# Output projection read straight from eight PSUM banks, weights rounded to bf16 on the chip, and waits carried by the instructions that need them

## The chip, the cores and the metric

The kernel runs on one Trainium2 chip. All 8 cores run the same program on different data: the input has 32 sequences of 2048 tokens with 1024 features, and each core gets 4 sequences and a full copy of the weights. Nothing is exchanged between cores. The metric is the device time of the slowest core in microseconds (us). On each core five engines work side by side, each through its own list of instructions in order: TensorE (PE, matmuls into PSUM), VectorE (DVE), ScalarE (ACT), GpSimd (POOL, which here touches SBUF alone) and SyncE (SP, which here only issues transfers).

## The reference, cut to what matters

One sandwich layer: banded attention and then a feed-forward block, each between two layernorms, each added to its input.

```python
x = x + layernorm(attn(layernorm(x)))     # attn: 16 heads of 64, window 512, rope
x = x + layernorm(ffn(layernorm(x)))
# attn
q = rope(h @ Wq.T + bq); k = rope(h @ Wk.T + bk); v = h @ Wv.T + bv
o = banded_softmax(q k^T / 8) v           # query block n sees blocks n-1 and n, 512 keys back
return o @ Wo.T + bo
# ffn, x_prev is x moved down by one token
xr = mu_r * x + (1 - mu_r) * x_prev;  xk = mu_k * x + (1 - mu_k) * x_prev
return sigmoid(xr @ Wr.T) * (square(relu(xk @ Wk.T)) @ Wv.T)
```

All is float32 outside; the kernel multiplies in bf16. The seven weights are 1024 x 1024, 4 MB each in float32 and 2 MB in bf16.

## The kernel before, in words

The work goes in 16 iterations of one block of 512 tokens (4 blocks per sequence). The feed-forward of a block runs one iteration late: the attention of block `it` is interleaved with the feed-forward of block `it - 1`, and after the last iteration the last feed-forward runs alone. An iteration, as PE goes through it, has four stages:

1. **V and rope.** `v_group`, 8 groups of 8 matmuls for V, each into one bank of `pj0`/`pj1`, moved out by ACT (L345, `vx`). Then `rope_pair` for p = 0..3: a query pair into `sA` and a key pair into `sB`, each 2 halves of 8 matmuls. DVE multiplies each half by the cosine and sine tables (L372, 4 of these per pair, into the two buffer pairs of `rsc`), POOL adds or subtracts the products (L379, 2 per pair, into `qT`, `kT`).
2. **Attention with feed-forward groups in between.** `scores`, the exponential on ACT (L426), the mask on DVE (L438, L446), `attend` (L463) and 24 `ffn_group`s. Each head pair ends with a transposing DMA from `ao` into `axh`.
3. **Output projection.** `wo_tile`, 4 token tiles of two groups of 8 matmuls into `pj0`/`pj1`. DVE adds the bias while it moves them out (L572, `oa`). Then, tile by tile, `o_chain`: statistics of the layernorm on DVE (L290 to L292: two halves, one merge), the reciprocal root on POOL (L293, L294), minus mean times that root on DVE (L298, `nm`), normalization on ACT (L591), the addition of the input `xs` on POOL (L593, `ys`), a store of `ys` to a DRAM scratch `yst`, the statistics of the second layernorm, ACT's normalization into `ht` (L607), and a transposing DMA of `ht` into `axh`. `xs`, `oa`, `ys` and `ht` have two slots each, so tile 2 uses the slots of tile 0 and tile 3 those of tile 1.
4. **Mixing with the previous token.** `mix` for 8 feature chunks: POOL takes the difference of neighbouring columns of `axh` (L632, `dx`), DVE makes `xr` and `xk` from it (L636). The first needs all four transposes of stage 3. The feed-forward of the next iteration reads `xr` and `xk`.

Stages 3 and 4 of one iteration overlap with stage 1 of the next on the other engines.

The order on each engine is written out by the program: code runs once in Python, `od.at(time, fn)` puts a step on an agenda, `od.step` moves a nominal clock forward, and each step appends instructions to the engines' lists. The nominal times settle only the order. `Sched.emit` turns tokens into semaphore waits: one `wait_ge` instruction per semaphore ahead of the instruction (L59).

All transfers but the first weight conversions are issued by SP in list order. The weights come to the kernel in float32. At the start POOL issues seven DMAs from DRAM to DRAM that round them to bf16 (L207, `wv_bf` and so on). From there three ring slots of 2 MB in SBUF are filled over and over, in the order wv, wq, wk, wr, wk2, wv2, wo: a slot is loaded again when the last matmul that reads it is done (`free_weight`). `load_x` loads tiles of `x` both for the first layernorm (`ln1_tile`) and, in stage 3, for the addition.

## Time and profile before

| what | value |
|---|---|
| three timed runs | 3160.61, 3161.99, 3252.86 us; median 3161.99 us |
| profiled execution | 3162.49 us, span of its slowest core 3159.6 us (core 0) |
| spans of the 8 cores | 3126.3 to 3159.6 us |
| busy share | PE 69%, DVE 51%, ACT 31%, POOL 31% |
| DMA | 504.48 MB, mean 160 GB/s |
| first matmul | 174.61 us after the span's start |
| start of the output projection, first and last iteration | 299.72 and 3041.07 us, 182.8 us per iteration |

The profile is one execution, seen by the hardware profiler on the slowest core. The page has the busy time of each engine, the span in 40 slices, the DMA queues, the chain of work that ended last, and the costliest groups of instructions. The trace behind it can be asked for the instructions of one engine in order of time, with the idle time ahead of each and what ended it.

### The profile page before, as it was taken

Reading aid. Unit: us, or ns where it says so; the run is one execution under the profiler, and the core shown is the slowest. Engines: PE = TensorE matmul, PEld = TensorE weight load, DVE = VectorE, ACT = ScalarE, POOL = GpSimd, SP = SyncE. Lnnn points to the kernel's source line nnn. Section 1 sums busy time; section 2 is a strip of 40 time slices with the busy share of each in tenths; the row PEclk is TensorE's granted clock in tenths of the full one; section 3 lists DMA queues with packets and bytes.
Section 4 is the critical chain, followed back from the end, with each engine's and each line's share of the span. In section 5 each row is a group of like instructions: output and inputs, shape, how many; then the busy total and the mean of one; then the engine's idle time right before and its main releaser. Section 6 shows DMA issues by size and latency. Waiting matters only on the chain.

```text
span 3159.6 us, 40297 instructions; the slowest of 8 cores (3126.3 to 3159.6 us)
## 1 busy us (share of the span) xinstructions
PE 2183.5 (69%) x13222; PEld 943.3 (30%) x13456; DVE 1605.2 (51%) x2952; ACT 965.5 (31%) x1121; POOL 975.1 (31%) x1051
## 2 busy tenths in 40 slices
PE   0064686767877677787867678686877768687765
PEld 0022232332323233232323233242333324233322
DVE  0044555455654546555554556555555555545454
ACT  0012251432414133241612224161532225152331
POOL 0031414233241423324142332514233241414332
PEclk9996898898988889898988989898988889898987
DMA  9944365563646646354654636465564645556352
GB/s 107 162 120 121 120 181 188 144 198 125 181 134 182 190 138 204 132 175 144 186 183 142 213 124 189 130 189 182 147 207 133 194 136 171 173 165 203 111 191 71
DMA packets 287212, 504.48 MB, mean 160 GB/s; under 512 B 214624, under 2 KB 214752, under 8 KB 272224
## 3 DMA queue, kind: packets, MB, share of 16 engines
q1 hardware_dynamic: 286448, 487.22, 50.4%
q0 software_dynamic: 560, 14.68, 4.2%
q8 instruction: 111, 1.82, 0.2%
q14 instruction: 93, 0.76, 0.1%
HBM read 399.07 MB, written 81.79 MB: 152 GB/s over the span
## 4 chain that ended last, share of the span: by engine, by line
PE 24%; DMA 23%; DVE 15%; POOL 15%; issue 9%; another core or an unknown queue 5%; SPq 4%; ACT 3%; DVEq 0%; POOLq 0%; ACTq 0%
DMA xs<-x 15%; PE pj L278 14%; DVE rsc L372 5%; DMA axh<-ht 5%; POOL ys L593 4%; PE av L463 3%; POOL qT L379 3%; DVE xk L636 3%; DMA ys<-yst 3%; PE sB L278 2%; POOL dx L632 2%; POOL ys L549 2%; SPq L180 2%; PE sA L278 2%
## 5 line engine op out<-in xcount | busy, mean ns | idle before, releaser
L426 ACT ACTIVATE P<-sA,neg 128x1024 bf16<-128x1024 f32 (+2 forms) x304 | 310.7, 1022 | 813.3 <-PE sA L419 813.2
L278 PE MATMUL pj<-ring,xr 128*128 128x512 bf16 x1940 | 513.6, 410 | 51.3 <-DVE xr L636 35.5
L278 PE MATMUL pj<-ring,hfm 128*128 128x512 bf16 x1006 | 288.7, 448 | 331.8 <-DMA hfm<-ht 177.5
L293 POOL TENSOR_SCALAR mv<-mv 128x1 f32<-128x1 f32 x256 | 58.0, 226 | 1305.2 <-DVE mv L292 993.1
L278 PE MATMUL pj<-ring,axh 128*128 128x512 bf16 x1002 | 265.4, 420 | 144.9 <-DVE oa L572 110.9
L426 ACT ACTIVATE P<-sB,neg 128x1024 bf16<-128x1024 f32 (+1 forms) x304 | 324.7, 1068 | 98.1 <-PE sB L419 97.8
L278 PE MATMUL sB<-hfm,ring 128*128 128x512 bf16 x1008 | 270.7, 426 | 117.3 <-DVE rsc L372 115.7
L463 PE MATMUL av<-vx,P 128*128 128x65 bf16 x4480 | 194.6, 200 | 179.7 <-DVE P L446 179.7
L278 PEld LDWEIGHTS pj<-ring,xr 128*128 128x128 bf16 x2048 | 193.1, 103 | 305.4 <-issue 142.2
L278 PE MATMUL sA<-hfm,ring 128*128 128x512 bf16 x1001 | 241.6, 393 | 32.5 <-DVE rsc L372 31.3
L278 PEld LDWEIGHTS pj<-ring,hfm 128*128 128x128 bf16 x1024 | 109.8, 111 | 510.2 <-issue 437.8
L278 PE MATMUL pj<-xk,ring 128*128 128x512 bf16 x978 | 240.1, 386 | 5.4 <-issue 4.3
L463 PEld LDWEIGHTS av<-vx,P 128*128 128x128 bf16 x4480 | 167.2, 102 | 242.7 <-issue 234.3
L636 DVE SCALAR_TENSOR_TENSOR xr<-dx,murs,axh 128x512 bf16<-128x512 bf16 x128 | 116.6, 911 | 236.6 <-POOL dx L632 236.6
L591 ACT ACTIVATE oa<-oa,nm,rs 128x1024 f32<-128x1024 f32 x64 | 79.2, 1237 | 487.6 <-DVE nm L298 487.6
L379 POOL TENSOR_TENSOR qT<-rsc 128x512 bf16<-128x512 f32 x128 | 159.3, 1264 | 175.2 <-DVE rsc L372 175.2
L379 POOL TENSOR_TENSOR kT<-rsc 128x512 bf16<-128x512 f32 x128 | 159.3, 1266 | 148.7 <-DVE rsc L372 148.7
L593 POOL TENSOR_TENSOR ys<-oa,xs 128x1024 f32<-128x1024 f32 x64 | 150.1, 2346 | 173.3 <-ACT oa L591 81.5
L549 POOL TENSOR_TENSOR ys<-oa,ys 128x1024 f32<-128x1024 f32 x64 | 150.1, 2345 | 163.3 <-DMA ys<-yst 124.8
L278 PEld LDWEIGHTS pj<-ring,axh 128*128 128x128 bf16 x1024 | 104.8, 106 | 305.3 <-issue 226.6
L632 POOL TENSOR_TENSOR dx<-axh 128x512 bf16<-128x512 bf16 x128 | 145.2, 1145 | 148.8 <-DMA axh<-ht 113.2
L278 PEld LDWEIGHTS sB<-hfm,ring 128*128 128x128 bf16 x1024 | 107.2, 107 | 276.7 <-issue 189.3
(53 smaller groups left out, 2579.0 us busy)
## 6 DMA issues: line engine op xcount, KB each, us to landing
ring<-wv_bf SPq DMA_DIRECT2D x32, 2048.0 KB, 13.0
ring<-wk_bf SPq DMA_DIRECT2D x32, 2048.0 KB, 9.8
xs<-x SPq DMA_DIRECT2D x128, 512.0 KB, 5.4
ring<-wq_bf SPq DMA_DIRECT2D x16, 2048.0 KB, 10.6
ring<-wo_bf SPq DMA_DIRECT2D x16, 2048.0 KB, 9.4
yst<-ys SPq DMA_DIRECT2D x64, 512.0 KB, 4.4
...
ys<-yst SPq DMA_DIRECT2D x64, 512.0 KB, 5.8
```

The lines of the kernel that those rows point to most:

```text
L180: return sch.op("sync", lambda e: e.dma_start(out=o, in_=i), waits, stream, 16)
L278: tok = mm(lambda e, a=a, b=b, i=i: e.matmul(dst, a, b, start=(i == 0), stop=(i == n - 1)), ws, tok=(i == n - 1))
L293: t3 = pool(lambda e: e.tensor_scalar(mv[k][:, 1:2], mv[k][:, 1:2], eps, None, ALU.add), [t2])
L372: t = dve(lambda e, slot=slot, tab=tabs[q2], src=src, bcol=bcol: e.scalar_tensor_tensor(rsc[:, BS * slot:BS * (slot + 1)], src, bcol, tab[ ...
L379: lambda e, q2=q2, op=op, md=md, dst=dst: e.tensor_tensor(dst[:, BS * md:BS * (md + 1)], rsc[:, BS * 2 * q2:BS * (2 * q2 + 1)], rsc[:, BS ...
L426: t = act(lambda e: e.activation(out=view(buf, BS * s + lo, [[2560, 2], [1, BS - lo]]), in_=view(bankt, lo, [[BS, 2], [1, BS - lo]]), func ...
L463: tm = mm(lambda e, qt=qt, sl=sl, vs=vs, c=c, i=i, last=last: e.matmul(av[hd][:, 65 * qt:65 * (qt + 1)], buf[:, 2560 * hd + BS * sl + 128 ...
L549: tz = pool(lambda e: e.tensor_tensor(ys[sl][:, :], oa[sl][:, :], ys[sl][:, :], ALU.add), [tn, ty])
L591: t6 = act(lambda e: e.activation(out=oa[sl][:, :], in_=oa[sl][:, :], func=AF.Identity, scale=rs[k][:, :], bias=nm[k][:, :]), [t5])
L593: t7 = pool(lambda e: e.tensor_tensor(ys[sl][:, :], oa[sl][:, :], xs[sl][:, :], ALU.add), [t6, tx_res[tj], free.take("y%d" % sl), y_read[sl]])
L632: t1 = pool(lambda e: e.tensor_tensor(dx[sl][:, :], axh[:, PITCH * c + 16:PITCH * c + 528], axh[:, PITCH * c + 15:PITCH * c + 527], ALU.su ...
L636: tk[c] = dve(lambda e, dst=dst, mu=mu: e.scalar_tensor_tensor(dst[:, BS * c:BS * (c + 1)], dx[sl][:, :], mu[:, c:c + 1], axh[:, PITCH * c ...
```

## The change

- **Waits.** On all engines but PE the last of an instruction's waits is set on the instruction itself; further ones stay instructions of their own.
- **Weights.** The seven DRAM-to-DRAM conversions are gone. SP loads the float32 weights in 56 chunks of 512 KB into six staging areas (the space of `xr`, `xk`, `tr`), DVE (wv, wq, wk), ACT (wo, wr, wv2) and POOL (wk2) round them. The first 24 chunks go straight into the three ring slots and each slot is then stored to its `_bf` scratch; the other 32 go through quarters of `kT[1]` into the scratch. Matmuls of the first iteration wait chunk by chunk.
- **Banks.** The 8 PSUM banks get names. V's 8 groups take one bank each. Rope frees `sA` and `sB` by halves.
- **Output projection.** `wo_tile` writes tile `tj` into banks 2 tj and 2 tj + 1; the bias enters as a first matmul of 2 rows (`ones2`, `bohl`: its high and low bf16 parts). `o_chain` takes the statistics from PSUM; DVE adds PSUM times the root to `xs` into `ys` (two halves, no subtraction of the mean, to which the second layernorm is blind). `s2` issues ACT's `ht` and then a pass of ACT that adds `nm` to `ys`, and the store to `yst` follows that pass; a `ys` slot is given back by the store.
- **Mixing.** `xr` and `xk` are formed from the current column and `mu - 1`; the agenda times of several steps are others.

```diff
@@ Sched.emit
-            for k, v in need.items():
+            waited.update(need)
+            need = list(need.items())
+            own = need[-1:] if eng_name != "tensor" else []
+            for k, v in need[:len(need) - len(own)]:
                 eng.wait_ge(semh[k], v)
-                waited[k] = v
             inst = fn(eng)
+            for k, v in own:
+                inst.wait_op(semh[k], v, "sem-ge")
@@ weights
-    for n in wnames:
-        t_wc[n] = sch.op("gpsimd", lambda e, n=n: e.dma_start(
-            out=wbf[n].rearrange("p (a b) -> p a b", a=4), in_=wdram[n].rearrange("p (a b) -> p a b", a=4)),
...
+    def load_chunk(n, c):
+        i = conv[0]
+        conv[0] += 1
+        sl = i % 6
+        t = dma("g%d" % sl, stage[sl], wdram[n][:, D * c:D * (c + 1)], [t_stage[sl]])
+        return i, sl, t
+
+    def cast_chunk(n, c, eng, ld):
+        i, sl, t = ld
+        if n in ("wv", "wq", "wk"):
+            dst = ring[wnames.index(n)][:, D * c:D * (c + 1)]
+            after = []
+        else:
+            dst = kT[1][:, D * (i % 4):D * (i % 4 + 1)]
+            after = [t_half[i % 4]]
...
+        t_stage[sl] = tc
+        chunk_tok.setdefault(n, []).append(tc)
+        if n in ("wv", "wq", "wk"):
+            if c == 7:
+                k = wnames.index(n)
+                t_put[k] = dma("wc" + n, wbf[n][:, :], ring[k][:, :], [tc])
+                wc_all[n].append(t_put[k])
+        else:
+            t_half[i % 4] = dma("u%d" % (i % 4), wbf[n][:, D * c:D * (c + 1)], dst, [tc])
+            wc_all[n].append(t_half[i % 4])
@@ v_group
-        bk = bank()
+        bk = ALL_BANKS[g]
@@ wo_tile
-            tm = group(pj[bk][:, :],
...
+        banks = ALL_BANKS[2 * tj:2 * tj + 2]
+            dst = BANK[banks[hh]]
+            mm(lambda e, dst=dst, hh=hh: e.matmul(dst, ones2[:, :], bohl[:, BS * hh:BS * (hh + 1)],
+                                                  start=True, stop=False),
+               [free.take(banks[hh]), t_bob[0], t_one2])
...
-            t = dve(lambda e, bk=bk, hh=hh: e.tensor_tensor(
-                oa[sl][:, BS * hh:BS * (hh + 1)], pj[bk][:, :], bob[:, BS * hh:BS * (hh + 1)], ALU.add),
-                [tm, oa_t[0], t_bob[0]])
@@ o_chain
+        k, t2, t4 = ln_stats([BANK[banks[0]], BANK[banks[1]]], toks, EPS)
...
             t5 = neg_mean_rstd(k, t2, t4)
-            t6 = act(lambda e: e.activation(out=oa[sl][:, :], in_=oa[sl][:, :], func=AF.Identity,
-                                            scale=rs[k][:, :], bias=nm[k][:, :]), [t5])
-            t7 = pool(lambda e: e.tensor_tensor(ys[sl][:, :], oa[sl][:, :], xs[sl][:, :], ALU.add),
-                      [t6, tx_res[tj], free.take("y%d" % sl), y_read[sl]])
+            ty = free.take("y%d" % sl)
+            for hh in range(2):
+                t7 = dve(lambda e, hh=hh: e.scalar_tensor_tensor(
+                    ys[sl][:, BS * hh:BS * (hh + 1)], BANK[banks[hh]], rs[k][:, :],
+                    xs[sl][:, BS * hh:BS * (hh + 1)], ALU.mult, ALU.add), [tx_res[tj], ty, t4])
+                free.give(banks[hh], t7)
...
-            yst_tok[(it, tj)] = dma("y%d" % sl, yst[it % 2, r0:r0 + 128, :], ys[sl][:, :], [t7])
+            k2, u2, u4 = ln_stats([ys[sl][:, 0:BS], ys[sl][:, BS:D]], [t7, t7], EPS)

             def s2():
...
+                u5 = neg_mean_rstd(k2, u2, u4)
+                u6 = act(lambda e: e.activation(out=ht[sl][:, :], in_=ys[sl][:, :], func=AF.Identity,
+                                                scale=rs[k2][:, :], bias=nm[k2][:, :]),
+                         [u5, free.take("ht%d" % sl)])
+                u7 = act(lambda e: e.activation(out=ys[sl][:, :], in_=ys[sl][:, :], func=AF.Identity,
+                                                bias=nm[k][:, :]), [t5])
+                r0 = 128 * tj
+                yst_tok[(it, tj)] = dma("y%d" % sl, yst[it % 2, r0:r0 + 128, :], ys[sl][:, :], [u7])
+                free.give("y%d" % sl, yst_tok[(it, tj)])
@@ mix
-                            od.at(od.now + 4.0 + 2.0 * c, lambda c=c: mix(it, c))
+                    od.at(od.now + 7.0 + 2.5 * c, lambda c=c: mix(it, c))
...
-        for dst, mu, tk in ((xr, mus[0], xr_tok), (xk, mus[1], xk_tok)):
+        for dst, mu, tk in ((xr, mum[0], xr_tok), (xk, mum[1], xk_tok)):
...
-                axh[:, PITCH * c + 15:PITCH * c + 527], ALU.mult, ALU.add), [t1])
+                axh[:, PITCH * c + 16:PITCH * c + 528], ALU.mult, ALU.add), [t1, t_mum])
```

Three places where the lists change. First **VectorE in the output projection of an iteration with a full window**: before, between the second layernorm's statistics of the tiles (`nm0`, `nm1`, `nm3`, `nm5` are the first layernorm of tiles 0 to 3; `nm2`, `nm4`, `nm6`, `nm7` the second).

```order
L572 TENSOR_TENSOR oa0<-pj0,bob 128x512 [waits cT,cG]
L298 TENSOR_SCALAR nm1<-mv1,rs1 128x1 [waits cV,cG]
L290 BN_STATS stt2<-ys0 128x6
L291 BN_STATS stt2<-ys0 128x6
L292 BN_AGGR mv2<-stt2 128x2 [waits cV]
L572 TENSOR_TENSOR oa0<-pj1,bob 128x512 [waits cT]
L290 BN_STATS stt3<-oa0 128x6 [waits cV]
L291 BN_STATS stt3<-oa0 128x6
L292 BN_AGGR mv3<-stt3 128x2 [waits cV]
```

The change, from tile 1 on to tile 2 (`sB` holds tile 1, `av0`/`av1` tile 2; `x1`, `y0` and so on are the semaphores of the `xs` and `ys` slots):

```order
L371 TENSOR_SCALAR nm2<-mv2,rs2 128x1 [waits cV,cG]
L665 SCALAR_TENSOR_TENSOR ys1<-sB,rs2,xs1 128x512 [waits x1,y1]
L665 SCALAR_TENSOR_TENSOR ys1<-sB,rs2,xs1 128x512
L364 BN_STATS stt3<-ys1 128x6 [waits cV]
L364 BN_STATS stt3<-ys1 128x6
L365 BN_AGGR mv3<-stt3 128x2 [waits cV]
L371 TENSOR_SCALAR nm1<-mv1,rs1 128x1
L364 BN_STATS stt4<-av0 128x6 [waits cT]
L364 BN_STATS stt4<-av1 128x6 [waits cT]
L365 BN_AGGR mv4<-stt4 128x2 [waits cV]
L371 TENSOR_SCALAR nm4<-mv4,rs4 128x1 [waits cV,cG]
L665 SCALAR_TENSOR_TENSOR ys0<-av0,rs4,xs0 128x512 [waits x0,y0]
```

The addition into `ys` now stands on DVE. That of tile 2 waits for `y0`, the transfers of the slot that tile 0 used, and the `nm1` that ACT needs for tile 0 stands behind all of tile 1's work.

Second **ScalarE at the same place**: before,

```order
L591 ACTIVATE oa0<-oa0,nm0,rs0 128x1024 [waits cV]
L591 ACTIVATE oa1<-oa1,nm1,rs1 128x1024 [waits cV]
L607 ACTIVATE ht0<-ys0,nm2,rs2 128x1024 [waits cV,h0]
L591 ACTIVATE oa0<-oa0,nm3,rs3 128x1024 [waits cV]
L607 ACTIVATE ht1<-ys1,nm4,rs4 128x1024 [waits cV,h1]
L345 CAST vx1<-pj0 128x8x64 [waits cT]
L591 ACTIVATE oa1<-oa1,nm5,rs5 128x1024 [waits cV]
L345 CAST vx1<-pj1 128x8x64 [waits cT]
L607 ACTIVATE ht0<-ys0,nm6,rs6 128x1024 [waits cV,h0]
L345 CAST vx1<-pj0 128x8x64 [waits cT]
L345 CAST vx1<-pj1 128x8x64 [waits cT]
L607 ACTIVATE ht1<-ys1,nm7,rs7 128x1024 [waits cV,h1]
```

and the change:

```order
L676 ACTIVATE ht0<-ys0,nm1,rs1 128x1024 [waits cV,h0]
L680 ACTIVATE ys0<-ys0,nm0 128x1024
L676 ACTIVATE ht1<-ys1,nm3,rs3 128x1024 [waits cV,h1]
L680 ACTIVATE ys1<-ys1,nm2 128x1024
L418 CAST vx0<-sA 128x8x64 [waits cT]
L676 ACTIVATE ht0<-ys0,nm5,rs5 128x1024 [waits cV,h0]
L680 ACTIVATE ys0<-ys0,nm4 128x1024
L418 CAST vx0<-sA 128x8x64 [waits cT]
L418 CAST vx0<-sB 128x8x64 [waits cT]
L676 ACTIVATE ht1<-ys1,nm7,rs7 128x1024 [waits cV,h1]
L680 ACTIVATE ys1<-ys1,nm6 128x1024
L418 CAST vx0<-sB 128x8x64 [waits cT]
```

ACT's pass over `oa` ahead of the addition is gone; a pass over `ys` stands behind each `ht`, and the evictions of V (`vx`) stand behind these pairs.

Third **SyncE at the same place**: before,

```order
L180 DMA xs0<-x 128x1024 [waits cG]
L180 DMA yst<-ys0 128x1024
L180 DMA xs1<-x 128x1024 [waits cG]
L180 DMA yst<-ys1 128x1024
L180 DMA yst<-ys0 128x1024 [waits cG]
L180 DMA ring0<-wk_bf 128x8192 [waits cT]
L183 DMA_TRANSPOSE axh<-ht0 128x8x128 [waits cS]
L183 DMA_TRANSPOSE axh<-ht1 128x8x128 [waits cS]
L180 DMA yst<-ys1 128x1024 [waits cG]
L183 DMA_TRANSPOSE axh<-ht0 128x8x128 [waits cS]
L183 DMA_TRANSPOSE axh<-ht1 128x8x128 [waits cS]
```

and the change:

```order
L193 DMA xs0<-x 128x1024 [waits cV]
L193 DMA xs1<-x 128x1024 [waits cV]
L193 DMA yst<-ys0 128x1024 [waits cS]
L193 DMA yst<-ys1 128x1024 [waits cS]
L193 DMA ring2<-wk_bf 128x8192 [waits cT]
L196 DMA_TRANSPOSE axh<-ht1 128x8x128
L196 DMA_TRANSPOSE axh<-ht0 128x8x128
L193 DMA yst<-ys0 128x1024 [waits cS]
L196 DMA_TRANSPOSE axh<-ht0 128x8x128
L193 DMA yst<-ys1 128x1024 [waits cS]
L196 DMA_TRANSPOSE axh<-ht1 128x8x128
```

The stores to `yst` now wait for ACT (`cS`), each behind the pass over `ys`, and the load of wk and the transposes of `ht` stand behind the stores of tiles 0 and 1. The last transpose stands behind the last store in both.

## Rows read from the trace of the kernel before

**Rows 1.** The page: its first line, and part 1.

```profile
span 3159.6 us, 40297 instructions; the slowest of 8 cores (3126.3 to 3159.6 us)
...
PE 2183.5 (69%) x13222; PEld 943.3 (30%) x13456; DVE 1605.2 (51%) x2952; ACT 965.5 (31%) x1121; POOL 975.1 (31%) x1051
```

**Rows 2.** Engines by window; us from start, length, busy, PEclk, DMA share, GB/s.

```profile
60.00:100.00 40.00, 0.00 (x0) 0.00 (x0) 0.00 (x0) 0.00 (x0) 0.00 (x0) 1.00 1.01 112
140.00:168.00 28.00, 0.00 (x0) 0.00 (x0) 0.74 (x2) 0.00 (x0) 0.00 (x0) 1.00 0.90 297
230.00:252.00 22.00, 3.72 (x34) 1.83 (x32) 1.28 (x3) 5.44 (x7) 0.35 (x1) 0.50 0.73 239
```

**Rows 3.** PE in time order: start, us, line, tiles, [idle before <-releaser].

```profile
174.61 5.50 PE L278 MATMUL pj<-ring,hfm 128*128 128x512 bf16 x16 [174.61 <-DMA hfm<-ht]
...
299.72 10.52 PE L278 MATMUL pj<-ring,axh 128*128 128x512 bf16 x47
...
1603.44 1.01 PE L278 MATMUL pj<-ring,axh 128*128 128x512 bf16 x2 [5.09 <-DVE oa L572]
...
1689.24 0.40 PE L419 MATMUL sB<-qT,kT 64*128 64x256 bf16 x2 [3.69 <-DVE rsc L372]
```

**Rows 4.** DMA issues of 1590 to 1600: KB each, us to landing.

```profile
xs<-x SPq DMA_DIRECT2D x1, 512.0 KB, 12.0
```

**Rows 5.** POOL in time order, from 1600.

```profile
1607.15 2.34 POOL L593 TENSOR_TENSOR ys<-oa,xs 128x1024 f32<-128x1024 f32 x1 [3.75 <-DMA xs<-x]
...
1618.67 2.35 POOL L593 TENSOR_TENSOR ys<-oa,xs 128x1024 f32<-128x1024 f32 x1 [2.19 <-ACT oa L591]
...
1625.52 2.34 POOL L593 TENSOR_TENSOR ys<-oa,xs 128x1024 f32<-128x1024 f32 x1 [2.68 <-ACT oa L591]
...
1638.98 2.03 POOL L632 TENSOR_TENSOR dx<-axh 128x512 bf16<-128x512 bf16 x2 [7.30 <-DMA axh<-ht]
...
1671.98 2.49 POOL L379 TENSOR_TENSOR kT<-rsc 128x512 bf16<-128x512 f32 x2 [1.87 <-DVE rsc L372]
```

**Rows 6.** DVE in time order, output projection to end of rope.

```profile
1629.00 0.68 DVE L290 BATCH_NORM_STATS2 stt<-ys 128x6 f32<-128x512 f32 x1
...
1630.38 0.21 DVE L292 BATCH_NORM_AGGREGATE mv<-stt 128x2 f32<-128x12 f32 x1
1631.79 0.21 DVE L298 TENSOR_SCALAR nm<-mv,rs 128x1 f32<-128x1 f32 x1 [1.20 <-POOL rs L294]
...
1653.49 1.44 DVE L636 SCALAR_TENSOR_TENSOR xr<-dx,murs,axh 128x512 bf16<-128x512 bf16 x1 [3.08 <-POOL dx L632]
...
1673.35 0.75 DVE L372 SCALAR_TENSOR_TENSOR rsc<-sA,bqs,cosb 128x512 f32<-128x512 f32 x1 [0.86 <-POOL kT L379]
1674.57 1.41 DVE L372 SCALAR_TENSOR_TENSOR rsc<-sA,bqs,sinb 128x512 f32<-128x512 f32 x2 [0.47 <-POOL kT L379]
...
1677.50 0.75 DVE L372 SCALAR_TENSOR_TENSOR rsc<-sB,bks,cosb 128x512 f32<-128x512 f32 x1 [0.86 <-POOL qT L379]
...
1688.35 0.74 DVE L372 SCALAR_TENSOR_TENSOR rsc<-sB,bks,cosb 128x512 f32<-128x512 f32 x1
```

**Rows 7.** ACT in time order, end of the output projection.

```profile
1632.40 1.24 ACT L607 ACTIVATE ht<-ys,nm,rs 128x1024 bf16<-128x1024 f32 x1 [6.67 <-DMA axh<-ht]
1633.55 1.05 ACT L345 CAST vx<-pj 128x512 bf16<-128x512 f32 x2
1634.49 1.25 ACT L607 ACTIVATE ht<-ys,nm,rs 128x1024 bf16<-128x1024 f32 x1
```

**Rows 8.** DMA issues of 1616 to 1632, as Rows 4.

```profile
yst<-ys SPq DMA_DIRECT2D x2, 512.0 KB, 3.4
```

**Rows 9.** SP in time order, same place: start, us of issuing.

```profile
1615.12 6.31 SPq L180 DMA_DIRECT2D yst<-ys  x2
1621.51 0.38 SPq L180 DMA_DIRECT2D ring<-wk_bf  x1
1621.99 8.57 SPq L183 DMA_TRANSPOSE axh<-ht  x2
```

More of the change, by code:

```diff
@@ L240, in take_weight @@
         used[0] += 1
-        cur[n] = (ring[slot], tok)
+        cur[n] = (ring[slot], tok if isinstance(tok, list) else [tok] * 8)
     def free_weight(n, tok):
@@ L507, in ffn_group @@
                        [(w[:, D * ci + 128 * dk:D * ci + 128 * (dk + 1)], xk[:, BS * ci:BS * (ci + 1)])
-                        for ci in range(8)], [free.take("pj%d" % bk), wt], xk_tok)
+                        for ci in range(8)], [free.take("pj%d" % bk), wt[0]], xk_tok)
             od.step(GROUP)
@@ L630, in mix @@
+        od.at(od.now + 3.0, s1)
     def mix(it, c):
@@ L678, in build_core @@
         free_weight("wv", tv)
+        while len(chunk_tok["wk"]) < 8:
+            od.step(0.5)
         for p in range(4):
```

194 lines of the change are left out of this document (116 added, 78 removed).

## The prediction

> **What bounds the kernel now.** Read the page first: no engine is full, PE is busy 69% of a span of 3159.6 us [rows 1]. So the end is set by waits, and they differ by stage. Then read the windows of the start and PE in time order. For 174.61 us PE does nothing [rows 3]: the DRAM-to-DRAM conversions fill the DMA engines (share 1.01, while 112 GB/s are moved) [rows 2], and the first tiles of `x` queue behind them. The first output projection starts at 299.72 [rows 3]. Last read one steady boundary between two iterations, engine by engine. There PE waits for others; the chain that ends last is this: the tile of `x` for the addition lands at 1607.15, 12.0 us after its issue, since the load of wq is ahead of it [rows 4, 5]; four tiles go one by one through DVE, ACT and POOL; ACT's `ht` of tile 2 waits 6.67 us for the transpose of tile 0 to leave the `ht` slot [rows 7]; the last transpose releases `dx` at 1638.98 [rows 5]; DVE and POOL then mix and do the rope until 1688.35 + 0.74 = 1689.09 [rows 6], and only then the second score matmul goes, at 1689.24 [rows 3]. From `x` to `dx` 31.8 us, from `dx` to the end of rope 50.1 us. Whatever moves `dx` moves all that follows, because DVE takes mixing steps ahead of rope in its list. PE's own waits for banks in the projection, 5.09 us in one place [rows 3], lie beside this chain.
>
> **The change, part by part.** The sum is made against the profiled execution, 3162.49 us, which is 0.5 us above the median of the runs, 3161.99.
>
> *Start.* Before, the output projection starts at 299.72. After it, SP's list holds, ahead of the last `axh` transpose of the first attention: 56 float32 chunks (29.4 MB), their bf16 stores (14.7 MB), three ring loads (6.3), 8 tiles of `x` (4.2) and 12 cosine or sine tables (3.1), together 57.7 MB. The best long stretch before moves 297 GB/s, with ring loads and `x` in flight; the stretch with two ring loads in the first attention moves 239 [rows 2]. I take 297, since the chunks too are big plain copies: 194 us. The bias is now built after that by a transfer in, a chain of four small DVE steps per half and a transfer out, where before DVE added it directly; I put 10 us for it, between nothing and the 12.0 us of a slow transfer [rows 4]. So the projection starts at 204 in place of 299.72: 95 us gained. Ends: 239 GB/s gives 241 + 10, 49 gained; and full DMA share in the 297 row, 297 / 0.90 = 330 GB/s, gives 175 + 5, 120 gained. Rounding itself (24 chunks on DVE, 24 on ACT, 8 on POOL) hides under these transfers: a pass over 1024 columns on ACT takes 1.24 us [rows 7], a chunk 0.52 MB / 297 = 1.8 us. If DMA ran faster than that, the 15 roundings that stand ahead of the first exponentials in ACT's list would be late next.
> The Trainium skill (DMA: Bandwidth & Descriptors, Specifications) gives about 358 GB/s as a core's limit at HBM; that would make it 161 us and the gain 128, and no row here holds such a rate for long.
>
> *The chain from `x` to `dx`.* I replay it from the order excerpts with durations of the rows. Pieces: two additions from PSUM, as two rope products, 1.4 [rows 6]; statistics of two halves with their merge, 1630.38 + 0.21 - 1629.00 = 1.6; merge to `nm` through POOL, 1631.79 - 1630.38 = 1.4 from the merge's start, 1.2 from its end [rows 6]; `ht` and the new pass of ACT, the second starting 1.15 after the first, 2.5 with the hand-over [rows 7]; a store 3.4 [rows 8] and 0.1 ahead of it.
> Tile 0: `x` is there at 1607.15 as before. Additions and second statistics end at 1610.1. Tile 1: its statistics 1611.7, its root 1612.9, additions and second statistics with the short steps between 1616.1, `nm1` 1616.3. Only now can ACT make `ht` of tile 0 and then the pass over `ys`: 1618.8. The store lands at 1622.3. That is new: tile 2's additions on DVE wait for it, because they write into the same slot, and DVE is ready for them at about 1619. Before, POOL's addition of tile 2 went at 1618.67, and its store of tile 0 had long been issued [rows 5]. Tile 2: 3.0 and `nm3` 0.2, so 1625.5; ACT 1628.0; store 1631.5. Tile 3 waits for that in the same way: additions and statistics 1634.5, last `nm` 1635.9, where before it was 1631.79 [rows 6]. Behind the waiting additions DVE has nothing urgent; PE's V groups 6 and 7 wait for the banks, which is cheap as PE is early.
> SP: the load of wk now stands behind the store of tile 1, so it goes at 1628.6, where it went at 1621.51, right behind a store, too [rows 9]. Transposes behind it come late: before, ACT got the slot back 1632.40 - 1621.51 = 10.9 us after that load was issued, while SP itself needed 8.57 us to issue two transposes [rows 7, 9]. So `ht` of tile 2 starts at 1639.5. Then in ACT's list: its pass over `ys` to 1641.9, two evictions (1.05) to 1642.9, `ht` of tile 3 to 1644.2, its pass to 1645.3, then on SP the store (0.4), the transpose, and `dx`, which before came 1638.98 - 1635.74 = 3.2 after that `ht` ended [rows 5, 7]. **`dx` starts at 1649.0, 10 us later per iteration.** Ends: if the transposes weren't held up by the load, `ht` of tile 2 goes at 1636 and the loss is 6.5; if the two stores need 5 us in place of 3.4, it is 13.
>
> *Mixing and rope.* Two chunks stand ahead of the first rope products on DVE in place of three, and one more behind. From `dx` to the first product 4.5 us (7.4 before). Then DVE four times waits for a `dx` that stands behind two rope steps of POOL (2.49), each time 3.08 as in the one row shown [rows 5, 6]; before it did so twice in full. Products 0.66 each, six chunks left at 1.3: the third pair starts 32.5 after the first product, and from there the cycle of 1677.50 - 1673.35 = 4.15 us holds four times [rows 6], the last product ending 0.8 earlier than a full cycle: 32.5 + 3 x 4.15 + 3.3 = 48.3, in all 52.8 against 50.1. So 2.7 us more, between 0 (if the waits overlap) and 5. Freeing `sA` and `sB` by halves lets PE start earlier, but DVE and POOL close that cycle between them, so it is put at nothing; without them PE would close it at its own pace.
>
> *Waits on the instructions.* The hand-over from POOL to DVE in the rope cycle is 0.86 less the 0.74 that the product takes, about 0.12 us, and there are some 40 late hand-overs on the path per iteration. All of them gone would be 5 us, none 0; I take a third of each, 2 us: a signal still has to travel.
>
> *Other edits.* The bias matmuls (8 per iteration) lie in PE's slack of the projection. POOL loses 2.35 us per tile, DVE loses the evictions and gains the additions: neither ends the chain. The aligned `axh` operand changes no count and is put at nothing; collisions with POOL (1.44 in place of 0.74) [rows 6] stay.
>
> *Sum.* 3162.5 - 95 + 16 x 10 + 15 x 2.7 - 16 x 2 = **3236 us**, 2.3% more. Ends of the terms together, half of them at a time: about 3120 to 3310.
>
> **The rivals.**
> (a) *Faster: the new chain is shorter, as ACT's normalization and POOL's addition are out of it.* It decides if a `ys` slot comes back within 2.8 us of `nm` (against 6.0 above) and the transposes pass the load of wk. For it: the removed passes are 1.24 and 2.35 us per tile [rows 5, 7]. Against: the slot needs two ACT passes, 2.5, before the store begins. Then the last `nm` is at 1629.4 and `dx` at 1635.6, 3.4 us earlier; with rope 0.7 earlier in all: 3162.5 - 95 - 16 x 3.4 + 40 - 32 = 3022 us.
> (b) *Neither: the loss is the small end and the start the large one.* 6.5 per iteration, rope +1, start 120: 3162.5 - 120 + 104 + 15 - 32 = 3130 us.
> (c) *Waits matter more.* An instruction that waits for itself is decoded already when its signal comes; with all 5 us per hand-over chain saved the sum is 3236 - 16 x 3 = 3188 us. The Trainium skill (Perfetto Trace Analysis, Per-engine timelines) says just this: a VectorE or ScalarE instruction waits in a queue of the engine while the sequencer decodes on, a sequencer's own instruction blocks it. The row bears it out only as far as there is a hand-over to shorten.
> (d) *The start gains little*, DMA at 239 GB/s and SP's list blocked by its waits: 49 gained, 3282 us.
>
> **How the numbers follow.** Chances: forecast 0.42, (a) 0.18, (b) 0.15, (c) 0.12, (d) 0.13. Two per cent, about what a measurement of this kernel can tell from no change, are 3098.8 and 3225.2. Faster takes (a) and a little of (b): 0.20. Within takes (b), (c) and the lower third of the forecast: 0.36. Slower takes the rest of the forecast and (d): 0.44. The range from 3060 to 3310 leaves out most of (a) and the far end of (d); the forecast's own range is 3170 to 3290.
>
> **What would show it.** First projection near 204 us in PE's order. DVE idle ahead of the `ys` addition of tiles 2 and 3, released by the store, about 3 us each. From the first `ys` addition to `dx` near 42 us where it was 31.8. ACT's `ht` of tile 2 released by the transpose. From `dx` to the end of rope near 53. I am wrong if `dx` comes within 32 us of `x`, or if the first projection starts after 250.

## The result, and the profile after

The changed kernel takes 3200.66 us (median of its runs) against 3166.99 us for the kernel before in the same comparison: ratio 1.0121, 95% interval 1.0076 to 1.0167. That is slower, clear of noise, and by less than 2%. All ratios here leave out runs that a lower granted clock on one die made longer, such as one of 3252.86 us of the kernel before, and two runs each are left behind the ratios of the kernel before with carried waits and with the chunked start. The profiled execution took 3197.36 us (span 3195.5 on core 2), 34.9 more than the one before.

The page of the changed kernel, spans first:

```profile
span 3195.5 us, 35642 instructions; the slowest of 8 cores (3173.9 to 3195.5 us)
PE 2242.3 (70%) x13344; PEld 943.6 (30%) x13584; DVE 1611.2 (50%) x2985; ACT 973.0 (30%) x1145; POOL 819.7 (26%) x988
```

POOL did 155 us less than before, DVE and ACT 6 and 8 us more, PE 59 more, and no engine is full: busy times don't tell why the kernel is slower. The stages do. I cut each profiled execution at four kinds of rows (first matmul of the output projection on `axh`, first addition into `ys`, first `dx`, end of the last rope product) and took the mean over the iterations 1 to 14 of the slowest core (of core 2 where a table says so); "first projection" is the first matmul on `axh`:

| kernel | first projection at | projection to addition | addition to `dx` | `dx` to end of rope | end of rope to projection |
|---|---|---|---|---|---|
| before | 299.7 | 17.0 | 31.7 | 50.6 | 83.8 |
| changed | 239.4 | 17.4 | 41.4 | 51.4 | 78.7 |

So 60 us are gained once; per iteration 9.7 are lost between addition and `dx`, 0.8 in rope, 0.4 ahead of the addition, and 5.1 are gained in the attention: -60 + 16 x 9.7 + 15 x (0.8 - 5.1) + 16 x 0.4 = +37, where the spans say 36.

The start. DMA of the changed kernel in its first 229 us, up to the last attend, as one row; below it two stretches of the table of windows (us, busy time and count of PE, PEld, DVE, ACT, POOL, granted clock, DMA share, GB/s), which answer to [rows 2]:

```profile
DMA packets 29543, 60.86 MB, mean 266 GB/s; under 512 B 14816, under 2 KB 14944, under 8 KB 28768
```

```profile
60.00:90.00 30.00, 17.12 (x57) 6.37 (x57) 10.75 (x16) 5.49 (x7) 1.78 (x2) 0.73 0.99 336
...
210.00:229.00 19.00, 8.60 (x91) 5.22 (x92) 8.46 (x24) 11.44 (x15) 0.98 (x2) 0.50 0.85 206
```

PE in the first attention and at the fold, in time order, which answers to [rows 3] (PE L352 and L638 at the end are the fold of the bias and the first bias matmul of the projection):

```profile
149.60 0.29 PE L491 MATMUL sA<-qT,kT 64*128 64x128 bf16 x2 [21.94 <-ACT P L498]
...
229.17 5.53 PE L352 MATMUL pj<-ring,bvb 128*128 128x512 bf16 x15 [0.22 <-issue]
238.87 0.58 PE L638 MATMUL sA<-bohl,ones 2*128 2x512 bf16 x1 [4.16 <-DMA bohl<-rel]
```

And ACT ahead of the first of these rows, then DVE later in the attention:

```profile
136.86 1.04 ACT L284 CAST kT<-tr 128x1024 bf16<-128x1024 f32 x1 [14.19 <-DMA tr<-wr]
...
147.61 1.04 ACT L284 CAST kT<-xk 128x1024 bf16<-128x1024 f32 x1 [4.34 <-DMA xk<-wr]
```

```profile
174.58 1.29 DVE L364 BATCH_NORM_STATS2 stt<-xs 128x6 f32<-128x512 f32 x2 [21.50 <-DMA xs<-x]
```

PE waits 21.94 us for an exponential, and that stands on ACT behind roundings that wait for their chunks, 14.19 us for one of them. Later DVE waits 21.50 us for a tile of `x`, which SP issued right behind two ring loads, with masks behind the statistics of that tile. The attention ends at 229; the bias then takes 9.7 us.

A steady boundary between two iterations. DVE first; start, duration, line, operation, and in brackets the idle time ahead and what ended it:

```profile
1577.99 1.41 DVE L665 SCALAR_TENSOR_TENSOR ys<-sA,rs,xs 128x512 f32<-128x512 f32 x2 [3.69 <-DMA xs<-x]
...
1591.56 1.41 DVE L665 SCALAR_TENSOR_TENSOR ys<-av,rs,xs 128x512 f32<-128x512 f32 x2 [2.37 <-DMA yst<-ys]
...
1594.45 0.16 DVE L371 TENSOR_SCALAR nm<-mv,rs 128x1 f32<-128x1 f32 x1
...
1600.26 1.41 DVE L665 SCALAR_TENSOR_TENSOR ys<-pj,rs,xs 128x512 f32<-128x512 f32 x2 [2.99 <-DMA yst<-ys]
...
1604.23 0.21 DVE L371 TENSOR_SCALAR nm<-mv,rs 128x1 f32<-128x1 f32 x1 [0.92 <-POOL rs L367]
```

ACT and SP at the same place (answers to [rows 7, 9]), and POOL's first `dx` (to [rows 5]):

```profile
1594.71 1.24 ACT L676 ACTIVATE ht<-ys,nm,rs 128x1024 bf16<-128x1024 f32 x1 [5.80 <-DVE nm L371]
...
1596.89 0.56 ACT L418 CAST vx<-sA 128x512 bf16<-128x512 f32 x1
1609.93 1.24 ACT L676 ACTIVATE ht<-ys,nm,rs 128x1024 bf16<-128x1024 f32 x1 [12.47 <-DMA axh<-ht]
```

```profile
1588.93 8.40 SPq L193 DMA_DIRECT2D yst<-ys  x2
1597.38 0.43 SPq L193 DMA_DIRECT2D ring<-wk_bf  x1
1597.86 10.06 SPq L196 DMA_TRANSPOSE axh<-ht  x2
```

```profile
1619.59 2.04 POOL L703 TENSOR_TENSOR dx<-axh 128x512 bf16<-128x512 bf16 x2 [15.39 <-DMA axh<-ht]
```

From the first addition, 1577.99, to `dx`, 1619.59: 41.6 us. The additions of tiles 2 and 3 wait for stores, 2.37 and 2.99. The `nm` of tile 1 at 1594.45 stands behind the waiting addition of tile 2, so `ht` of tile 1, its store, the load of wk and the transposes come late, and `ht` of tile 2 waits 12.47 us for the slot that the first transpose gives back.

### The profile page after: what moved, and what is told of

Same layout as the page of the kernel before. It is cut to its first block, busy times and chain, and to the rows that moved or that the text cites. A ratio compares the mean times of both kernels' runs of the same rounds, so it can differ in the third digit from the quotient of the medians.

```text
span 3195.5 us, 35642 instructions; the slowest of 8 cores (3173.9 to 3195.5 us)
## 1 busy us (share of the span) xinstructions
PE 2242.3 (70%) x13344; PEld 943.6 (30%) x13584; DVE 1611.2 (50%) x2985; ACT 973.0 (30%) x1145; POOL 819.7 (26%) x988
## 4 chain that ended last, share of the span: by engine, by line
DMA 29%; DVE 24%; PE 21%; POOL 13%; ACT 4%; issue 4%; SPq 4%; POOLq 0%; DVEq 0%; ACTq 0%
DMA xs<-x 14%; PE pj L352 12%; DMA axh<-ht 7%; DVE rsc L444 6%; POOL qT L451 5%; DVE stt L364 5%; POOL kT L451 4%; PE av L536 3%; DVE xr L707 3%; DVE xk L707 3%; POOL dx L703 2%; SPq L193 2%; DMA ys<-yst 2%; ACT ys L680 2%; DVE ys L665 2%
## 5 line engine op out<-in xcount | busy, mean ns | idle before, releaser
L352 PE MATMUL pj<-ring,xr 128*128 128x512 bf16 x1931 | 501.7, 404 | 74.5 <-DVE xr L707 51.7
L352 PE MATMUL sA<-hfm,ring 128*128 128x512 bf16 x1008 | 322.2, 484 | 269.3 <-DVE rsc L444 212.0
L707 DVE SCALAR_TENSOR_TENSOR xr<-dx,mum,axh 128x512 bf16<-128x512 bf16 x128 | 130.4, 1019 | 425.4 <-POOL dx L703 425.4
L676 ACT ACTIVATE ht<-ys,nm,rs 128x1024 bf16<-128x1024 f32 x64 | 79.4, 1241 | 847.8 <-DVE nm L371 657.5
L352 PE MATMUL sB<-hfm,ring 128*128 128x512 bf16 x1008 | 247.1, 395 | 105.4 <-DVE rsc L444 92.5
L352 PEld LDWEIGHTS pj<-ring,xr 128*128 128x128 bf16 x2048 | 191.7, 102 | 318.1 <-issue 150.4
L536 PE MATMUL av<-vx,P 128*128 128x65 bf16 x4480 | 188.2, 198 | 132.4 <-DVE P L519 132.4
L352 PEld LDWEIGHTS sA<-hfm,ring 128*128 128x128 bf16 x1024 | 117.1, 118 | 468.2 <-issue 411.4
L352 PE MATMUL pj<-xk,ring 128*128 128x512 bf16 x981 | 239.4, 384 | 4.5 <-issue 3.2
L703 POOL TENSOR_TENSOR dx<-axh 128x512 bf16<-128x512 bf16 x128 | 133.7, 1060 | 239.8 <-DMA axh<-ht 235.4
L491 PE MATMUL sB<-qT,kT 64*128 64x512 bf16 (+3 forms) x896 | 127.7, 335 | 93.2 <-DVE rsc L444 56.0
L511 DVE TENSOR_TENSOR P<-P,tri 128x1536 bf16<-128x1536 bf16 (+1 forms) x128 | 129.4, 1011 | 113.5 <-ACT P L498 112.8
L364 DVE BATCH_NORM_STATS2 stt<-xs 128x6 f32<-128x512 f32 x128 | 82.1, 684 | 196.7 <-DMA xs<-x 196.7
L352 PEld LDWEIGHTS sB<-hfm,ring 128*128 128x128 bf16 x1024 | 99.6, 101 | 251.3 <-issue 154.7
L491 PE MATMUL sA<-qT,kT 64*128 64x128 bf16 (+3 forms) x896 | 122.4, 322 | 54.7 <-ACT P L498 32.9
```

Of the source, the lines that this page charges most:

```text
L352: tok = mm(lambda e, a=a, b=b, i=i: e.matmul(dst, a, b, start=(i == 0), stop=(i == n - 1)), ws, tok=(i == n - 1))
L364: t1 = dve(lambda e, i=i: e.bn_stats(stt[k][:, 6 * i:6 * (i + 1)], halves[i]), [toks[i]])
L491: tm = mm(lambda e, c=c, ks=ks, po=po, hd=hd, qlo=qlo, qhi=qhi: e.matmul(bankt[:, BS * hd + qlo:BS * hd + qhi], ks[po:po + 64, BS * md + 1 ...
L511: P_tok[pi % 2] = dve(lambda e: e.tensor_tensor(r, r, m, ALU.mult), [t, t_const])
L536: tm = mm(lambda e, qt=qt, sl=sl, vs=vs, c=c, i=i, last=last: e.matmul(av[hd][:, 65 * qt:65 * (qt + 1)], buf[:, 2560 * hd + BS * sl + 128 ...
L676: u6 = act(lambda e: e.activation(out=ht[sl][:, :], in_=ys[sl][:, :], func=AF.Identity, scale=rs[k2][:, :], bias=nm[k2][:, :]), [u5, free. ...
```

## The experiments

Stages of each run's profile, cut as above (ratios to the kernel before, with 95% intervals):

| kernel | ratio | first projection at | proj. to addition | addition to `dx` | `dx` to rope end | rope end to proj. |
|---|---|---|---|---|---|---|
| changed, plain waits | 1.0328 (1.0302 to 1.0354) | 243.8 | 17.3 | 43.1 | 52.2 | 80.1 |
| before, carried waits | 0.982 (0.9783 to 0.9856) | 296.2 | 16.3 | 31.1 | 49.7 | 81.7 |
| the same, chunked start | 0.963 (0.9605 to 0.9655) | 236.7 | 17.2 | 30.9 | 49.7 | 81.6 |
| changed, wk earlier | 0.9924 (0.9889 to 0.9958) | 236.0 | 18.4 | 35.6 | 51.4 | 79.0 |
| changed, four slots | 1.000 (0.9978 to 1.0021) | 236.0 | 17.6 | 37.9 | 51.4 | 79.8 |
| both | 0.9746 (0.9722 to 0.9771) | 246.8 | 17.8 | 31.9 | 51.4 | 79.6 |
| both, `x` earlier | 0.9543 (0.952 to 0.9566) | 240.0 | 13.8 | 31.9 | 51.4 | 80.0 |
| eviction, wk and `x` earlier | 0.947 (0.9451 to 0.9488) | 235.4 | 14.1 | 30.2 | 49.7 | 82.1 |
| changed, chunks later (core 2) | 1.0118 (1.0056 to 1.018) | 231.7 | 17.5 | 40.9 | 51.4 | 79.2 |
| all moves | 0.9255 (0.9228 to 0.9281) | 241.7 | 14.6 | 27.7 | 49.7 | 79.2 |

### The changed kernel with plain waits

```diff
-            waited.update(need)
-            need = list(need.items())
-            own = need[-1:] if eng_name != "tensor" else []
-            for k, v in need[:len(need) - len(own)]:
+            for k, v in need.items():
                 eng.wait_ge(semh[k], v)
+                waited[k] = v
             inst = fn(eng)
-            for k, v in own:
-                inst.wait_op(semh[k], v, "sem-ge")
```

> The changed kernel with each wait again an instruction of its own ahead of the instruction that needs it. In the changed kernel the stretch from the end of rope to the next output projection is 78.7 us where it was 83.8. Theory: that is the waits carried by the instructions, so the stretch comes back to about 83.8 and the time to 3200 + 15 x 5 = about 3275 us (ratio to the kernel before 1.034). If the hand-overs of the chain from x to dx and of rope shorten as well, those stretches grow too, by 1 to 2 us per iteration, and it is 3290 to 3305. Rival: the 5 us come from banks given back earlier (score banks freed by halves, V into eight banks); then the stretch stays at 78.7 and the time at 3200.

1.0328 against 1.0121: the carried waits are worth 2.1%, 65 us. They save 1.7 us between addition and `dx`, 0.8 in rope, 1.4 in the attention, some 4 per iteration. A rope product of DVE that waits for POOL shows it; of the first iteration, the same product with plain waits and then as changed:

```profile
93.21 0.75 DVE L440 SCALAR_TENSOR_TENSOR rsc<-sA,bqs,cosb 128x512 f32<-128x512 f32 x1 [0.86 <-POOL kT L447]
```

```profile
93.54 0.75 DVE L444 SCALAR_TENSOR_TENSOR rsc<-sA,bqs,cosb 128x512 f32<-128x512 f32 x1 [0.72 <-POOL kT L451]
```

0.14 us less idle time. DVE's idle time ahead of `nm`, while POOL makes the root, is 1.21 with plain waits and 0.99 as changed:

```profile
1610.61 0.21 DVE L367 TENSOR_SCALAR nm<-mv,rs 128x1 f32<-128x1 f32 x1 [1.21 <-POOL rs L363]
```

```profile
1588.97 0.21 DVE L371 TENSOR_SCALAR nm<-mv,rs 128x1 f32<-128x1 f32 x1 [0.99 <-POOL rs L367]
```

Such an idle time holds more than one hand-over: two beside POOL's first rope product, from DVE to POOL and back; three beside the two steps of the root. Taken one by one, each gets 0.07 us shorter (last section), and PE, whose waits stay plain, gains nothing.

The attention stays at 80.1, not 83.8: of the 5.1 us gained there the waits gave 1.4, so the theory that they gave all of it falls. The larger part came from something else in the change.

### The kernel before with carried waits, and with the chunked start as well

The first has the lines of the change on `Sched.emit` alone. The second adds the lines of the change on chunks (`load_chunk`, `cast_chunk`, `convert`, `next_load` and the waits for them); eviction and bias addition are as before.

> The kernel before with only the waits carried by the instructions. Theory: end of rope to next output projection 83.8 to about 78.7, x to dx 31.7 less at most 2, so 3162 - 75 = about 3085 us, down to 3055 (ratio 0.966 to 0.976). Rival (the 5 us come from banks): 3162, ratio 1.00.

> The kernel before with carried waits and with the weights rounded on chip from chunks, but the output projection evicted as before and the bias added by VectorE as before. Theory: the first output projection starts at 239 less the 9.7 us of building the bias row, about 229 to 232, so 68 us less than with carried waits alone: about 3017 us if that one gives 3085. Rival: the start is paid back later (weight stores or the first FFN late in the second iteration), then the gain over carried waits alone is under 40 us.

0.982 is between theory and rival: 57 us, not 75. The attention falls from 83.8 to 81.7 there; the rest of the way to 78.7 belongs to the part that this kernel lacks. The start gives 296.2 - 236.7 = 59.5 us and a ratio 0.019 lower, 60 us: nothing of it is paid back later. The start itself varies: in all runs here with the chunked start and the chunks in their first order, the first projection lies between 235.4 and 246.8.

So **what is left of the change, the projection from PSUM with its banks, order of mixing and due times, costs 1.0121 / 0.963 = 1.051**, about 155 us; the two other parts give back some 120. The stages agree: 16 x 10.5 between addition and `dx`, 15 x 1.7 in rope, 16 x 0.2 ahead of the addition and 2.7 at the start, less 15 x 2.9 in the attention, make 155.

PE's idle time ahead of the attend matmuls over the whole run (row of the groups: busy, mean ns, idle), of the kernel before, with carried waits, of the changed kernel with plain waits, and of the changed kernel:

```profile
L463 PE MATMUL av<-vx,P 128*128 128x65 bf16 x4480 | 194.6, 200 | 179.7 <-DVE P L446 179.7
```

```profile
L467 PE MATMUL av<-vx,P 128*128 128x65 bf16 x4480 | 194.3, 200 | 148.6 <-DVE P L450 148.6
```

```profile
L532 PE MATMUL av<-vx,P 128*128 128x65 bf16 x4480 | 188.9, 198 | 145.3 <-DVE P L515 145.3
```

```profile
L536 PE MATMUL av<-vx,P 128*128 128x65 bf16 x4480 | 188.2, 198 | 132.4 <-DVE P L519 132.4
```

PE waits for the masks of DVE: 179.7 us before, 31 less with carried waits alone; the changed kernel with plain waits has 145.3, 34 less without them; both together make 132.4. So PE's waits for masks are 34 of the 56 us (15 x 3.7) that the attention is shorter with plain waits. What took these 34 is open. A further part is TensorE's clock: the granted clock of this stretch, as a mean over its iterations and all cores, is 0.904 before and 0.915 with plain waits; for some 71 us of matmuls that is at most 0.9 us per iteration (an estimate). The change also gives later due times to the first layer norm, whose statistics stand on DVE among the masks and wait for `x`, and it frees the score banks by halves; neither was tried alone.

### The load of wk earlier

```diff
+        if tj == 1:
+            wk_at[0] = len(sch.ops["sync"])      # ahead of x tile 3
         tx_res[tj + 2] = load_x(it, tj + 2)
...
+        n_sync = len(sch.ops["sync"])
         free_weight("wo", tw)
+        if len(sch.ops["sync"]) > n_sync:
+            sch.ops["sync"].insert(wk_at[0], sch.ops["sync"].pop())
```

> The changed kernel with the load of wk moved on the SP queue to just ahead of the last x tile of the projection, so it no longer stands between the second store and the transposes. Theory: ACT's ht of tile 2 waits 12.47 us for a transpose that SP can issue only behind that load; without it ht of tile 3 is held only by the last nm (1604.2 in the iteration read), so dx starts about 10 us earlier, y-to-dx 41.3 to about 31, time 3200 - 160 = about 3040 us. Rival 1: the load now collides with the last x tile and the first stores, the additions of tiles 2 and 3 wait 3 us longer each for the store, and the gain is under 4 us per iteration: 3136 or more. Rival 2: the transposes are slow in themselves (6.0 us to landing), whatever stands ahead of them: 3200.

5.8 us less to `dx`, 62 us in all: neither 10 nor under 4. (16 x 5.8 would be 93; the stretch ahead of the first addition grew by 1.0, and in the first iteration `dx` came 3.8 later.) The load was in the way; behind it the next wait came out. DVE and ACT of this run:

```profile
1580.71 1.41 DVE L666 SCALAR_TENSOR_TENSOR ys<-pj,rs,xs 128x512 f32<-128x512 f32 x2 [2.84 <-DMA yst<-ys]
...
1583.60 0.16 DVE L371 TENSOR_SCALAR nm<-mv,rs 128x1 f32<-128x1 f32 x1
```

```profile
1583.86 1.24 ACT L679 ACTIVATE ht<-ys,nm,rs 128x1024 bf16<-128x1024 f32 x1 [5.80 <-DVE nm L371]
```

`ht` of tile 2 now goes when its `nm` comes, and that stands behind the addition of tile 3, which waits 2.84 for a store. I had looked for the next wait at the last `nm` and overlooked this one.

### Four slots

```diff
+        yb, yn = (ys[sl], "y%d" % sl) if tj < 2 else (oa[sl], "oa%d" % sl)
...
-            ty = free.take("y%d" % sl)
+            ty = free.take(yn)
...
```

(Behind it `ys[sl]` becomes `yb`, and the stores of tiles 2 and 3 get semaphores of their own.)

> The changed kernel with tiles 2 and 3 of the output projection written into the two idle oa buffers in place of the ys slots of tiles 0 and 1, stored on semaphores of their own. The wait of VectorE for a store (2.4 and 3.0 us per iteration) goes. Theory: the first of these waits alone counts, since the second nm of tile 1 stands behind the addition of tile 2 and holds ht of tile 1, the second store, the load of wk and the transposes; the second one lies beside the transposes that stand behind that load. So dx 2.4 us earlier per iteration, time 3200 - 38 = about 3160 us. Rival 1: both waits lie on the path, -5.4 per iteration: 3114. Rival 2: transposes behind the load of wk set the end whatever VectorE does: 3200.

1.000 against 1.0121: 38 us, as the theory has it, though partly by luck. The stretch to `dx` fell by 3.5, not 2.4: the first wait is 2.5 on average, and the transposes behind the load gave the slot back 11.2 us after its issue in place of 12.0. The attention of the core read was 1.2 longer, which brings the sum back to the theory's. Only the first of the two waits was on the path; `ht` of tile 2 still waits for a transpose behind the load of wk:

```profile
1583.53 1.24 ACT L677 ACTIVATE ht<-oa,nm,rs 128x1024 bf16<-128x1024 f32 x1 [11.61 <-DMA axh<-ht]
```

### Both, and `x` earlier

The first has the two edits above together; the second adds this:

```diff
-        if tj < 2:
-            tx_res[tj] = load_x(it, tj)
...
         tav = attend(it, 7, 1)
+        for tj in range(2):
+            tx_res[tj] = load_x(it, tj)
         fill(2)
```

> Four slots and the earlier load of wk together. With the earlier load alone ht of tile 2 was released by its nm at 1583.60, which stands on VectorE behind the addition of tile 3, and that waits 2.84 for a store, after 2.61 for the one of tile 2. Theory: with both waits gone the stretch from the first y addition to dx falls from 35.5 to about 30, so 16 x 5.5 = 88 us less than with the earlier load alone (ratio to the kernel before 0.992 - 0.028 = about 0.965). Rival: the transposes of tiles 0 and 1, which stand behind the second store on SP, free the ht slots too late: gain under 2.5 per iteration, ratio 0.98 or more.

> As the one with four slots and the earlier load of wk, and the x tiles 0 and 1 of the output projection loaded two FFN groups earlier on SP, ahead of the load of wq. Theory: VectorE's wait of 3.3 us for x ahead of the first addition goes and dx comes 3.3 us earlier: 16 x 3.3 = 53 us less than the one with both, ratio about 0.95. Rival: the y tile of the last FFN tile now lands later behind the x tiles, POOL's FFN addition, which stands ahead of the root of tile 0, waits as much longer, and the time stays.

Both: 56 us less than wk alone, between theory and rival, 31.9 in place of about 30. In the later of the two runs the reason shows on DVE, SP and ACT:

```profile
1520.16 0.16 DVE L371 TENSOR_SCALAR nm<-mv,rs 128x1 f32<-128x1 f32 x1
```

```profile
1511.48 5.94 SPq L193 DMA_DIRECT2D yst<-ys  x2
1517.47 3.08 SPq L196 DMA_TRANSPOSE axh<-ht  x2
```

```profile
1522.50 1.24 ACT L678 ACTIVATE ht<-oa,nm,rs 128x1024 bf16<-128x1024 f32 x1 [4.96 <-DMA axh<-ht]
```

The `nm` of tile 2 is there at 1520.3, `ht` goes at 1522.5: the transpose of tile 0 stood on SP behind the second store, which SP waits for. So the rival's mechanism was true for the remainder. `x` earlier gives 4.0 us ahead of the first addition and 64 us in all, some more than the theory's 53; its rival falls.

### Eviction with the same two moves

> The kernel before with carried waits and the weights rounded on chip, eviction kept, and the load of wk and the x tiles moved on SP in the same way. It tells what the projection consumed from PSUM is worth when both have the same mended queue. Theory: POOL's wait of 3.7 to 4.5 us for x goes, and the transposes of tiles 0 and 1 no longer stand behind the load, 3 us: 16 x 6.5 = 104 us less than without these moves, ratio 0.963 - 0.033 = 0.93, so consuming from PSUM would lose even then (0.95). Rival: in this order the transposes stand behind the third store and POOL's additions set the end, so only x counts: 0.963 - 0.019 = 0.944, level with it.

The lines are those shown for wk and for `x`. 0.947: 51 us less (0.963 - 0.947), near its rival's 0.944. The wait for `x` goes. The transposes were not what held the rest, a store was; ACT's `ht` of tiles 2 and 3 are both released by `nm` in this run:

```profile
1504.91 2.34 POOL L655 TENSOR_TENSOR ys<-oa,xs 128x1024 f32<-128x1024 f32 x1 [4.16 <-DMA yst<-ys]
```

With these moves the eviction is still 0.7% ahead of the projection from PSUM, which had four slots besides. A version of it with the transposes moved too was not measured.

### Chunks later

```diff
-        od.at(1.0 + 1.3 * i if i < 24 else 32.0 + 2.0 * (i - 24), ...)
+        od.at(1.0 + 1.3 * i if i < 24 else 32.0 + 2.0 * (i - 24) if i < 32 else 80.0 + 2.0 * (i - 32), ...)
...
```

> The changed kernel with the 24 chunks of wr, wk2 and wv2, which the first iteration does not need, put later in the lists: from the middle of the first attention on, beside the first output projection. Theory: the first projection waits for the bytes that stand ahead of it on SP, 61.1 MB at 255 GB/s by 239 us. About 20 of the 24 chunks go behind the last transpose of the attention, 0.79 MB each with their stores, so 45 MB are left: 45.3 / 0.255 = 178 us, and the projection starts at 185 to 195. These bytes then run beside the projection, and dx of the first iteration needs the staging buffers free: 61 MB plus x and stores, 66 MB at 270 GB/s, about 245 us. So dx starts at about 250, where it was 288, 35 us gained in all: 3165, ratio 1.001. Rival 1: roundings ahead of the exponentials in ACT's list set the start, not the bytes: the projection starts no earlier than 225. Rival 2: the bytes only move behind the projection, x and transposes wait for them, dx starts at 280 or later and the time stays at 3195 or more.

1.0118, no change. The attention does end earlier, but the projection starts only at 231.2, and `dx` at 288.2, where it was 288.5 (core 2 in both). PE and ACT:

```profile
208.53 5.04 PE L352 MATMUL pj<-ring,bvb 128*128 128x512 bf16 x16
231.15 0.58 PE L638 MATMUL sA<-bohl,ones 2*128 2x512 bf16 x1 [17.58 <-DMA bohl<-rel]
```

```profile
187.99 1.04 ACT L284 CAST kT<-tr 128x1024 bf16<-128x1024 f32 x1 [26.74 <-DMA tr<-wr]
```

The bytes ahead of the attention did set its end (208.5 in place of 229.2), but not alone: a rounding on ACT waits 26.74 us for its chunk, behind three ring loads, with exponentials behind it (the first rival's mechanism, and its time: no earlier than 225), and from the fold to the projection it now takes 22.6 us, since SP loads the bias row behind chunks:

```profile
220.20 0.47 SPq L193 DMA_DIRECT2D rsc<-bo  x1
```

So the theory's 185 to 195 for the projection falls, and the second rival gave the time.

### All moves

Each transpose ahead of the store of its tile, and the due times of the mixing as in the kernel before, on top of the four slots and the moves of wk and `x`.

```diff
+            sync = sch.ops["sync"]
+            sync.insert([o is yst_op[tj] for o in sync].index(True), sync.pop())
...
-                    od.at(od.now + 7.0 + 2.5 * c, lambda c=c: mix(it, c))
+                    od.at(od.now + 4.0 + 2.0 * c, lambda c=c: mix(it, c))
```

> As the one with four slots, earlier load of wk and earlier x, and two further moves. First, each transpose of the projection stands on SP ahead of the store of its tile. In the run before, ht of tile 2 started at 1522.50, released by the transpose of tile 0 that was issued at 1517.47 behind the store of tile 1, while its nm was there at 1520.32; and the last transpose was issued at 1528.31, 1.4 us after its ht ended. Theory: first y addition to dx falls from 31.9 by 2.2 + 1 to 1.4, to about 28.5. Second, the mixing steps get the due times of the kernel before (three chunks ahead of the first rope products): dx to end of rope 51.4 to about 49.7. Together 5 us per iteration: 3019 - 80 = about 2940 us, ratio 0.93. Rival to the first: the transposes wait for their own landing (6 us) and 31.9 stays. Rival to the second: the aligned operand of the mixing or the halves of the score banks, not the order, make the 51.4, and it stays; both rivals together 0.954.

0.9255, 2926.28 us: both theories hold, 27.7 and 49.7. `ht` of tile 2 follows its `nm`, and `dx` comes 27.4 us after the first addition at 1451.06:

```profile
1470.67 0.16 DVE L371 TENSOR_SCALAR nm<-mv,rs 128x1 f32<-128x1 f32 x1
```

```profile
1470.92 1.24 ACT L679 ACTIVATE ht<-oa,nm,rs 128x1024 bf16<-128x1024 f32 x1 [2.86 <-DVE nm L371]
```

```profile
1478.46 2.04 POOL L709 TENSOR_TENSOR dx<-axh 128x512 bf16<-128x512 bf16 x2 [6.75 <-DMA axh<-ht]
```

This version beats both kernels, by 7.5% the one before. It is also 2.3% below the eviction with wk and `x` earlier (0.9255 / 0.947), which had neither these two moves nor the slots, so that doesn't tell which projection is better.

## Why the prediction was right, and where not

The forecast was 3236, the time 3200.66: inside the range and inside the forecast's own, on the side that was forecast, but 1.2% slower where the likeliest case said over 2%.

*From `x` to `dx`: right, and for its reason.* Forecast 42, measured 41.6 in the boundary read and 41.4 on average; with plain waits, as the durations of the sum had them, 43.1. With plain waits the replay holds step by step, counted from `x` (forecast, then mean of iterations 1 to 14): second `nm` of tile 0 at +9.2 and +9.2, tile 2's addition at +15.2 and +14.5, the load of wk at +21.5 and +20.6, last `nm` at +28.8 and +28.1, `ht` of tile 2 at +32.4 and +33.0. One piece was too short: the slot comes back 12.4 us after the load of wk is issued, where the sum took 10.9. In the changed kernel the steps ahead come earlier by up to 2.0, the last `nm` at +26.9, and the slot comes 12.0 after the load; that the end is hit within half a microsecond is these two cancelling. The two stores make DVE wait as described, and the load of wk holds the transposes. Each link was taken out on the chip and the chain gave way: four slots 3.5 us, wk 5.8, both 9.5, the transposes 4.2 more. Rival (a), 3.4 us earlier, would have needed just these edits; with them it came.

*Waits on the instructions: right kind, half the size.* I took 2 us per iteration, a third of all; they gave 4, 65 us in the changed kernel and 57 in the one before. The reading behind the term was wrong: the 0.74 that I took off the 0.86 is a product of DVE, which is no part of DVE's idle time. That time holds a product of POOL and two hand-overs. From POOL's end to DVE's start it is 0.105 us, of which 0.07 goes: two thirds, not one. At 0.07 each, 4 us are some 57 late hand-overs per iteration (an estimate), where I counted 40. Rival (c) had this right as a term. The Trainium skill (Perfetto Trace Analysis, Per-engine timelines) says that an instruction that waits for itself stands in its engine's queue while a sequencer's own instruction blocks it; the 0.86 that became 0.72 agrees.

*Start: the mechanism right, the size not.* 60 us in place of 95, near the low end of 49. Two things were mis-sized: the bytes, 60.86 MB by 229 us where I had 57.7, since I left the transposes out; and the rate, 266 GB/s where I took 297 from the best stretch. 336 is reached when only chunks and stores are issued. It is low where the 16 DMA engines aren't kept full: 181 at a share of 0.72 in the first 30 us, 250 at 0.84 from 120 to 150, 206 at 0.85 from 210 to 229, with six transposes. The transposes alone don't make it, since 180 to 210 has seven and 301. The roundings ahead of the exponentials were late at this rate already, not only at a faster one. 60.86 MB at 266 give 229 us, and 9.7 for the bias 239. The Trainium skill (DMA: Bandwidth & Descriptors, Specifications), with 358 GB/s, would have it 170 us (an estimate); the fastest of the stretches read had 336, and the measurement decides.

*Mixing and rope: mis-sized.* +2.7 forecast, +0.8 measured, +1.6 with plain waits. The four waits for a `dx` came, 2.94 us each in the boundary read. The order of the steps is the cause: the due times of before bring back 49.7, which is what the kernel before has with carried waits too.

*What no term had.* The attention is 3.7 us shorter with plain waits alone, 15 x 3.7 = 56 us. I looked at nothing there, since the diff moves no attention step; its cause is only narrowed down (above). Against the profiled execution the forecast is 39 us too high. All stages taken with plain waits, where the first projection comes at 243.8, the start gave 39 less than forecast, the chain cost 16 x 1.3 = 21 more, and the stretch ahead of the addition 5; the waits gave 33 more, the attention 56, and rope cost 15 x 1.1 = 16 less: 65 the one way, 105 the other, 40 net. So the point is near the time largely because terms that were off cancel: the size of the loss per iteration was forecast, the total was partly luck.

*The chances.* By their own list, 0.13 of (b), the 0.12 of (c) and a third of the forecast's 0.42 make 0.39 for a time within 2%, not 0.36, and 0.41 for slower, not 0.44. The time fell within, by neither (b) nor (c).
